# Two attentions in a software pipeline: the prepared batch's statistics and deviation one step sooner

### Which function is being tuned?

```python
h = _layernorm(x, axis=-1) * (1 + ca) + sa
x = x + ga * _L0_attn_ref(h, ...)          # rotary, causal
h = _layernorm(x, axis=-1) * (1 + cb) + sb
x = x + gb * _L0_ffn_ref(h, ...)           # 8 experts, best 2
...
h = _layernorm(x, axis=-1) * (1 + ca) + sa
x = x + ga * _L1_attn_ref(h, ...)          # differential: softmax - lam * softmax
h = _layernorm(x, axis=-1) * (1 + cb) + sb
x = x + gb * _L1_ffn_ref(h, ...)           # 8 experts, best 1, capacity
```

### Which lines change?

In step i the statistics and the deviation of batch i+3 are computed instead of those of batch i+2. The statistics move from slot 0 to slots 2 and 3 (layer 0) or 4 (layer 1) on VectorE, the deviation from the head of GpSimd's step to a place behind the query-key split (layer 0) or behind the attention output's scaling (layer 1). The normalization moves from slot 1 to slot 0 on ScalarE. In layer 1 the gather of batch i+4 is issued instead of that of i+3, and the weighting and combination of batch i+3 move from slot 9 to slots 1 and 2. Batch 0 (and the second gather) is done ahead of the loop, and the loop covers 24 steps in place of 27, the others written out.

```diff
-        loop_first, loop_steps = 2, (NB - 4) // 3 * 3
+        loop_first, loop_steps = 3, (NB - 6) // 3 * 3
...
-                    if s1 and L:
-                        load_gb(i + 3)
+                    if L:
+                        load_gb(i + 4)
...
-                    if s1 and s == 1:
+                    if s1 and s == 0:
                         b = i + 2
                         wait(act, e_rstd, L, b)
...
-                    if s == 9 and L == 1 and (not isinstance(i, int) or i + 3 < NB):
+                    if s == 1 and L == 1 and (not isinstance(i, int) or i + 3 < NB):
                         weigh(i + 3)
...
-                    if L and s == 9 and (not isinstance(i, int) or i + 3 < NB):
-                        combine(i + 3, k)
-                    if s1 and s == 0 and L <= k < 2 + L:
-                        stats(i + 2, 0, e_x2 if L else None, e_stats, e_aggr, e_xn, k - L)
+                    if not isinstance(i, int) or i + 3 < NB:
+                        if L and s == 2:
+                            combine(i + 3, k)
+                        if (s, k) in ((4, 0), (4, 2)) if L else (s, k) in ((2, 2), (3, 2)):
+                            stats(i + 3, 0, e_x2 if L else None, e_stats, e_aggr, e_xn, int((s, k) in ((4, 2), (3, 2))))
...
-                    if s1:
-
-                        b = i + 2
-                        wait(pool, e_xn, L, b - 1, own=w_pool)
-                        rstd(b, 0, e_aggr, e_veps, e_rstd)
...
-                    if s1 and L:
-                        gather(i + 3)
+                    if not isinstance(i, int) or i + 3 < NB:
+                        wait(pool, e_xn, L, i + 2, own=w_pool)
+                        rstd(i + 3, 0, e_aggr, e_veps, e_rstd)
+                    if L:
+                        gather(i + 4)
```

More of the change, by code:

```diff
@@ L505, in layer @@
                     load_gb(0)
+                    load_gb(1)
                 steps(sp, step)
@@ L607, in step @@
                         if s == 0 and L == 1 and isinstance(i, int) and i == -2:
-                            weigh(i + 2)
+                            weigh(0)
                         if s4 and s < GROUPS[L] // 4:
@@ L1492, in layer @@
                         combine(0, k)
+                for part in range(2):
+                    stats(0, 0, e_x2 if L else None, e_stats, e_aggr, e_xn, part)
                 steps(dve, step)
@@ L1715, in layer @@
                     gather(0)
+                    gather(1)
+                rstd(0, 0, e_aggr, e_veps, e_rstd)
                 steps(pool, step)
```

### What does the profiler show before the change?

One profiled execution on the slowest core, in us unless ns is written; L12 is line 12 of the kernel. 1 busy time (PEld: TensorE's weight loads), 2 busy tenths in 40 slices (PEclk: granted clock), 3 DMA queues, 4 the chain that ended last, 5 costly groups with the idle time before them and its releaser, 6 DMA issues.

```text
span 2699.3 us, 62804 instructions
## 1 busy us (share of the span) xinstructions
PE 2026.5 (75%) x16390; PEld 1284.1 (48%) x16391; DVE 1710.9 (63%) x4514; ACT 1366.2 (51%) x2969; POOL 1313.9 (49%) x1808
## 2 busy tenths in 40 slices
PE   3667777777777739997687788888778887878644
PEld 2445454545454439996244444444444444444322
DVE  3566666666666532221787877887787788788322
ACT  1345454544444414443376666666667666666511
POOL 1144444444444431111255666666566666665646
PEclk6799888988899969998698999999999999999867
DMA  6122222222222123442221222222122222212133
GB/s 177 48 67 66 70 60 75 59 76 59 75 60 75 43 67 123 123 123 74 65 63 48 76 69 61 62 70 74 47 76 69 62 61 70 69 49 56 51 117 126
DMA packets 172297, 199.53 MB, mean 74 GB/s; under 512 B 32158, under 2 KB 135918, under 8 KB 172016
## 3 DMA queue, kind: packets, MB, share of 16 engines
q1 hardware_dynamic: 157680, 165.87, 21.6%
q0 software_dynamic: 14336, 30.50, 3.6%
HBM read 120.11 MB, written 79.27 MB: 74 GB/s over the span
## 4 chain that ended last, share of the span: by engine, by line
PE 34%; issue 20%; POOL 13%; DVE 12%; ACT 9%; DMA 4%; SPq 2%; ACTq 1%; POOLq 1%; DVEq 1%
PE CS L842 5%; PE OB L859 5%; PE CS L1031 5%; PE AB L820 5%; PE AB L1019 3%; ACT PT L706 3%; POOL xs L1695 3%; POOL RSTD L1570 2%; DVE MX L1348 1%; POOL QK L1641 1%; ACT PARTS L688 1%; POOL RES L1644 1%; DVE KM L1330 1%; PE CS L1019 1%; PE MI L920 1%
## 5 line engine op out<-in xcount | busy, mean ns | idle before, releaser
L1348 DVE TENSOR_REDUCE MX<-AB 128x2 f32<-128x512 f32 (+1 forms) x1408 | 934.2, 682 | 361.9 <-PE AB L820 198.5
L706 ACT ACTIVATE PT<-CS 128x512 f32<-128x512 f32 x1408 | 761.3, 600 | 186.5 <-PE CS L842 146.1
L842 PE MATMUL CS<-QS,KM 128*128 128x256 bf16 (+1 forms) x3072 | 552.4, 275 | 60.1 <-ACT PT L706 57.9
L820 PE MATMUL AB<-KM,QS 96*128 96x512 bf16 x1024 | 412.4, 415 | 54.2 <-DVE MX L1348 32.9
L842 PEld LDWEIGHTS CS<-QS,KM 128*128 128x128 bf16 x3072 | 285.5, 104 | 242.3 <-ACT PT L706 101.6
L859 PE MATMUL OB<-PT,VB 128*32 128x256 f32 (+1 forms) x6144 | 391.6, 373 | 0.0
L859 PEld LDWEIGHTS OB<-PT,VB 128*32 128x32 f32 x6144 | 162.9, 110 | 163.0 <-issue 89.8
L1670 POOL TENSOR_TENSOR X<-X,YG 128x256 f32 (+1 forms) x64 | 54.0, 843 | 303.8 <-DVE YG L1317 303.8
L820 PEld LDWEIGHTS AB<-KM,QS 96*128 96x128 bf16 x1024 | 104.2, 102 | 188.8 <-DVE MX L1348 127.5
L713 ACT ACTIVATE TOK<-MI 128x144 f32<-128x144 f32 x192 | 55.9, 291 | 263.0 <-PE MI L883 262.5
L1651 POOL TENSOR_TENSOR RMS<-RMS,NHALF 128x32 f32<-128x32 f32 x32 | 174.3, 5448 | 5.4 <-POOL RMS L1649 5.0
(11 more groups left out here) (265 smaller groups left out, 3773.1 us busy)
## 6 DMA issues: line engine op xcount, KB each, us to landing
parts_dram<-PARTS SPq DMA_DIRECT2D x192, 128.0 KB, 2.0
QS<-parts_dram SPq DMA_DIRECT2D x384, 64.0 KB
MB<-mod_dram SPq DMA_DIRECT2D x64, 320.0 KB, 3.3
xs<-KM SPq DMA_DIRECT2D x32, 385.0 KB, 3.3
KU<-parts_dram SPq DMA_DIRECT2D x64, 192.0 KB
KM<-xs SPq DMA_DIRECT2D x71, 128.0 KB, 2.1
ys<-OT SPq DMA_DIRECT2D x71, 128.0 KB, 1.7
KU<-parts_dram SPq DMA_DIRECT2D x64, 128.0 KB
```

The source lines that it names most:

```text
L706: nc.scalar.activation(PT[:, (2 * G + kb) % 4, g0 * w:g1 * w], CS[n % 3][:, :], ACT.Exp).then_inc(e_exp.sem, 1)
L820: mm(bank[:, :].rearrange("p (j t) -> p j t", j=2), QS[0:ROWS, o, c, q * P:q * P + P], KM[0:ROWS, o, j:j + 2, c, :], start=True, stop=True ...
L842: x = mm(CS[n % 3][:, g * w:g * w + w], KM[:, o, j, c, kb * P:kb * P + P], QS[:, o, c, T - w:T], start=(g == 0), stop=bool(L), skip_group_ ...
L1348: v.tensor_reduce(dst, src, AX.X, ALU.max).then_inc(e_amax.sem, 1)
```

### How long did it take before?

| what | before |
|---|---|
| median time | 2706.49 us |
| profiled execution, its time | 2701.13 us |
| profiled execution, its span | 2699.3 us |
| busy: TensorE | 2026.5 us, 75% |
| busy: VectorE | 1710.9 us, 63% |
| busy: ScalarE | 1366.2 us, 51% |
| busy: GpSimd | 1313.9 us, 49% |
| mean granted TensorE clock | 0.89 of full speed |

### What did the forecast say?

The prediction took a chain closing once per batch step, through scatter, deviation and normalization, to bound both attentions; 109.5 us plus 15 less about 25 gave 100 us off, so 2606 us, range 2560 to 2672.

### Faster or slower?

Change in run time: -4.5%.

The changed kernel takes 2581.15 us (median of 4 runs, 2575.28 to 2589.84) against 2703.57 us for the kernel before on the same chip: a ratio of 0.9553, 95% interval 0.951 to 0.9596, or 122 us less. The forecast was 2606 us in a range of 2560 to 2672 us.

The account below looks back on a forecast made before the run.

Parts of the forecast that it names:

- the chain closes over scatter, deviation and normalization: Both attentions: a chain closing once per batch step was said to bind; 3.3 us with nothing else in a first-attention step.
- one term for the waits: Both attentions: TensorE's idleness before the normalization, taken as what lies on the path, should go: 109.5 us.
- exponentials released sooner: Second attention: exponentials that the blocked ScalarE had held up come sooner, adding some 15 us of gain.
- the next chain: GpSimd's scatter, second deviation and query-key sum in order, and combination delaying maxima in slot 2: about 25 us off the gain.
- The row: Profile waits before the normalization, read as ScalarE idle 2.9 us and TensorE 1.9 us in each of 58 steps.
- The way to the other side: Second attention: full GpSimd queue at deviation's new place loses 2.9 us and more per 32 steps; about 2,725 us; slower 0.07.

### Why was the prediction right?

**The main cause.** The gain comes from taking the deviation's four small GpSimd operations out of the place behind the scatter. With that alone undone, the deviation put at the end of GpSimd's step behind the scatter while the statistics stayed early and the normalization stayed in its earlier slot, the kernel took 2760.0 us against 2581.2 us for the changed kernel; with statistics, deviation and normalization all put back it took 2759.4 us. Either way some 178 us are lost, and moving the rest of the deviation's work without its place on GpSimd gains nothing that shows. GpSimd works through its program in order: behind the scatter, the deviation of the batch being prepared waited for the routing of a batch five places older, which it doesn't need, and ScalarE and TensorE waited for it in turn. The 178 us may be off by some tens of us: an edit that changes no operation, a shorter loop in the kernel before, moved its time by 42 us, and both of these edits move code too. That the two times agree to 1 us is partly chance, because TensorE lost the time by different waits, below.

**That the chain closes over scatter, deviation and normalization** was the prediction's ground, and it holds: ScalarE's wait for the deviation went from 168.5 us in 58 steps to 16.1 us in 4, and both attentions became shorter, from 27.08 to 25.31 us and from 39.11 to 36.22 us per step (28 steps each, by the starts of one copy in the trace). These two are 50 us and 81 us; some 5 us are lost elsewhere, for the span as a whole fell by 126 us. Part of the gain is TensorE's clock: in the 28 steps of the second attention the same 7525 matmuls kept it busy for 845.7 us in place of 883.7, at a mean granted clock of 0.97 in place of 0.94. No run parts what the clock gave from what the shorter waits gave.

**The size** was forecast as 100 us and measured as 122 us, and the nearness of the two is partly luck. The prediction added up one term for the waits (109.5 us of TensorE's idleness), one for exponentials released sooner (15 us), and took off 25 us for the next chain. Three things in it were wrong:

- The row. The 109.5 us were read as 1.9 us of TensorE's idleness in each of 58 steps. The row adds weight loads and matmuls that waited for the same thing at the same time: TensorE had waited 55.5 us, in 29 steps of the first attention and once, for 15.9 us, at the second one's start. By that row read rightly the second attention, where most was won, had nothing to win.
- What the wait was worth. Measured, putting the deviation back costs 178 us, 3.1 us for each of 58 steps. The nearer row was ScalarE's idleness, 168.5 us, though no run shows that it is the price: in the two kernels with the deviation late it was 185.5 and 219.3 us, for the same time. A blocked ScalarE holds up not only the transposes but all that stands behind the normalization in its program. In the kernel before, these were exponentials, which the prediction allowed 15 us for; TensorE's wait for them at its score matmuls (us in total, times, the longest), before and after:

```profile
PE CS L842 <- ACT PT L706: 57.9, 62, 2.7
PE CS L843 <- ACT PT L707: 3.9, 14, 0.5
```

  With the deviation late but the normalization in its earlier slot, that wait stayed small (6.2 us), and TensorE waited 101.7 us for ScalarE's copies of an older batch's results in place of 2.7 us. So the price depends on what stands behind the blocked operation, and in both places it was high.
- What the change costs beside. The prediction said nothing of the loop, which the change shortens from 27 to 24 steps and begins one step later. With that edit alone the kernel before took 2743.3 us against 2700.8 us: 42 us slower. The earlier gather and combination add little: with them and the shortened loop, but the deviation as before, it took 2759.4 us, 16 us more, part of which lies where nothing differs. From there the deviation's move wins 178 us and leaves 120. These are steps from one kernel to the next, so their sum has to come out; what the loop costs in the changed kernel no run shows.

**The way to the other side** that was named, a full GpSimd queue behind the deviation's new place, did not come about. In the first attention GpSimd idles 4.83 us after the moved deviation before the residual sum. In the second it waited 58.4 us in 27 steps for the value that this sum needs, and 13.8 us in 18 steps after the change: most of that idleness is used up, and no more. The way to a slower kernel that was really there is the loop: shortened in the kernel before, it alone cost 42 us.

**The normalization's earlier slot** is a small part. With the normalization in its old slot and the deviation early, the kernel took 2603.2 us, 22 us more than the changed kernel and all in the second attention, where in the old slot it stands between two groups of exponentials.

**What stays open** is the whole of the loop's 42 us. Shown is where TensorE and GpSimd pause and that the pauses move with the code: once per pass of the loop in the second attention TensorE stands about 3 us at the jump back with no releaser in the trace, in the kernel with the shortened loop 4.1 us and then a second time, 2.4 us; with only the first attention's loop shortened, the second time is a GpSimd pause of 3.2 us in front of the deviation, and that kernel took 2754.9 us. The steps that are written out have no such pause on TensorE. TensorE's pauses grow by 21 us in all with the shortened loop, from 24.1 to 45.5 us, half of the 42. They make up most of what the step with the jump gains, 3.7 us a pass; the two other steps of a pass gain 0.4 and 1.5 us without such a pause. That an engine waits there for its instructions fits, but was not tried by itself. Around such a pause the DMA view has more packets of the instruction queues than elsewhere, though it does not say for which engine; from 1921 to 1924 us in the changed kernel (packets, MB, share of 16 engines):

```profile
q8 instruction: 1, 0.02, 2.2%
q14 instruction: 2, 0.02, 2.0%
```

and in the 8 us from 1942 to 1950 us of the same kernel, away from the jump:

```profile
q8 instruction: 1, 0.02, 0.8%
q14 instruction: 1, 0.01, 0.5%
```

The Trainium skill's page "Runtime: NRT & Kernel Launch", section "Instruction fetch mechanics", states that a taken branch whose target isn't among the loaded pages stalls the engine until the target has been fetched; the pause at the jump, 2.7 to 4.7 us in the traces here, would agree with it, but no trace ties it to a fetch. In the changed kernel, with the second attention's loop begun a step earlier, TensorE's second pause is gone, and the time was 2569.6 us, too near to 2581.2 us to tell.

### What carries over to other kernels?

In a software pipeline, look on each in-order engine for small work of a young batch that stands behind large work of an old one: it closes a loop between the two that no data asks for, and a better first price for it than the wait of the engine at the far end is the idleness of the engine that the small work blocks, with all that this engine has queued behind: here 168.5 us of ScalarE's and not 55.5 us of TensorE's, where the move was worth some 178 us. Move the small work to where that engine idles, and look in the trace that it does idle there. Time a change of loop bounds by itself: in the kernel before it cost 42 us without changing one operation of a step.

### What did the runs show of the hardware?

The step in which a loop jumps back takes longer in the changed kernel, and by more than TensorE's pauses. The windows of three steps of the second attention in the changed kernel (us, busy us of each engine with its instructions, then TensorE's granted clock and DMA):

```profile
1877.35:1911.72 34.37, 29.44 (x269) 16.32 (x269) 31.53 (x79) 25.31 (x57) 24.29 (x32) 1.00 0.25 70
1911.72:1951.92 40.20, 31.50 (x269) 17.75 (x269) 31.55 (x79) 25.35 (x57) 24.29 (x32) 0.92 0.23 67
1951.92:1986.70 34.78, 29.60 (x269) 16.24 (x269) 31.79 (x79) 25.18 (x57) 24.71 (x32) 1.00 0.27 75
```

The step with the jump takes 5.4 to 5.8 us more than its neighbours, of which the two pauses, 2.79 and 1.99 us up to 1923.18 and 1926.27 us, are 4.8 us. TensorE's clock was at its full level, 2.4 GHz, through the steps beside it; in this one it was granted 0.92 of that on the mean. The chain of waits shows the maxima matmul behind the pauses and 2 us later:

```profile
1928.16 0.85 PE AB L821 x2
...
1930.32 0.22 PE AB L821
```

It takes 0.43 us first and 0.22 us then, so TensorE ran at 1.2 GHz for a while after it had stood idle; from 1924 to 1929 us its granted clock is 0.50. The Trainium skill's page "TensorE: Matmul & The Clock Gate", section "What's actually happening", has the lower level as the default that activity releases; the trace agrees, with 0.50 behind the pauses and 1.00 in the steps beside. Before the change none of this stood out: the three like windows there have no step at the full level.

```profile
2006.16:2045.67 39.51, 31.40 (x269) 16.83 (x269) 31.60 (x79) 25.55 (x57) 24.53 (x33) 0.96 0.23 66
2045.67:2083.71 38.04, 31.15 (x269) 17.14 (x269) 31.64 (x79) 25.54 (x57) 24.52 (x33) 0.96 0.24 67
2083.71:2122.39 38.68, 31.44 (x269) 17.70 (x269) 31.52 (x79) 25.36 (x57) 24.52 (x33) 0.91 0.24 66
```

The step with the jump (the third, its pause at 2095.44 us) is there no longer than its neighbours. That its pause fell into time in which the step waited for the scatter's chain would explain it, but isn't shown: with the loop shortened and that chain left as it was, the step with the jump took 42.5 us on the mean against 40.3 and 40.4 us for the two others of a pass. In the changed kernel the jump shows with some 6 us in each pass, 41.1 us against 34.8 and 34.4.
